# Four heads at a time in the value products of a fused decoder layer, with score products two groups ahead

### What is the reference?

```python
q, k, v = split_heads(rope(x @ Wq.T)), split_heads(rope(x @ Wk.T)), split_heads(x @ Wv.T)
q_feat, k_feat = elu(q) + 1, elu(k) + 1
mem_out = (q_feat @ (k_feat^T v)) / (q_feat . sum(k_feat))
attn = softmax(q k^T / sqrt(16)) @ v                      # 256 x 256 per head, 16 heads, 4 batches
x = layernorm(x + (g * mem_out + (1 - g) * attn) @ Wo.T)
x = layernorm(x + sigmoid(gate) * cross_attention(rmsnorm(x), ctx))   # 64 masked context tokens
x = layernorm(x + moe(x))   # 64 experts, top 8, capacity 64, inner size 96, gated MLP
```

### What was edited?

`weighted(q)` now does four heads, one per 32-column group, for two groups of scores at a time; it is called four times and not eight. `probs_more`, carved out of `early`, gives four buffers of probabilities. `second(6)` and `second(7)` are issued before the cross-attention's row sums and products, and the exponentials come earlier in ScalarE's order, ahead of the copies that stood before them. The copy of attention's first half to `att_f` comes between the exponentials of groups 6 and 7. The middle part of the next batch's split operands (`middle_part`) now comes after the last exponential. The room is taken from the weights' ring: RING goes from 8 to 7, LATE from 11 to 12.

```diff
-RING = 8
-LATE = 11
+RING = 7
+LATE = 12
+        probs_more = carve([2, 2, NT, T])
...
+        def probs_of(g):
+            return (probs, probs_more)[g % 4 // 2][:, g % 2]
...
-            s2_mm=GRP, s2_exp=GRP, av_mm=GRP, ...
+            s2_mm=GRP, s2_exp=GRP, av_mm=GRP // 2, ...
...
                 def exp_group(g):
                     need(act, "s2_mm", a, g + 1)
-                    if g >= 2:
-                        need(act, "av_mm", a, g - 1)
-                    nc.scalar.activation(probs[:, g % 2].rearrange("p a k t -> p (a k t)"), slot[g % 2][:], ACT.Exp,
+                    if g >= 4:
+                        need(act, "av_mm", a, (g - 4) // 2 + 1)
+                    nc.scalar.activation(probs_of(g).rearrange("p a k t -> p (a k t)"), slot[g % 2][:], ACT.Exp,
...
+                def attention_moved(half):
+                    need(act, "av_mm", a, 2 * (half + 1))
+                    nc.scalar.activation(att_f[:, 2 * half:2 * half + 2].rearrange("p g t -> p (g t)"), O[:, half, :],
+                                         ACT.Copy).then_inc(S["att_ev"], 1)
...
                     exp_group(0)
                     exp_group(1)
                     if b is not None:
                         context_weights_exp(1)
-                        context_turned(0)
+                    exp_group(2)
+                if b is not None:
+                    context_turned(0)
+                if a is not None:
+                    exp_group(3)
                 if b is not None:
                     context_turned(1)
-                    if a is None:
-                        weight_sums_moved()
                 if c is not None:
                     high_part()
                 if a is not None:
-                    exp_group(2)
+                    exp_group(4)
+                    exp_group(5)
                 if c is not None:
                     features_exp()
...
                 if a is not None:
-                    exp_group(3)
-                    if b is not None:
-                        weight_sums_moved()
+                    exp_group(6)
+                    attention_moved(0)
+                if b is not None:
+                    weight_sums_moved()
+                if a is not None:
+                    exp_group(7)
                 if c is not None:
                     middle_part()
                 if a is not None:
-                    exp_group(4)
-                if a is not None:
-                    exp_group(5)
-                    exp_group(6)
-                    for i in range(2):
-                        if i == 1:
-                            exp_group(7)
-                        ...
+                    attention_moved(1)
...
-                def weighted(g):
+                def weighted(q):
...
-                    need(pe, "s2_exp", a, g + 1)
+                    need(pe, "s2_exp", a, 2 * q + 2)
                     for k in range(NT):
-                        for i in range(2):
-                            h = 2 * g + i
-                            r, q = h % HG, h // HG
-                            m = mm(O[r * VW:(r + 1) * VW, ...], vaug[:, k, h, :],
-                                   probs[:, g % 2, i, k, :], k == 0, k == NT - 1)
+                        for r in range(HG):
+                            m = mm(O[r * VW:(r + 1) * VW, ...], vaug[:, k, q * HG + r, :],
+                                   probs_of(2 * q + r // 2)[:, r % 2, k, :], k == 0, k == NT - 1)
...
                     second(2)
                 if b is not None:
                     context_turned(0)
+                if a is not None:
+                    second(3)
+                if b is not None:
                     context_turned(1)
                 if a is not None:
                     weighted(0)
-                if a is not None:
+                    second(4)
+                    second(5)
                     weighted(1)
-                    second(3)
+                    second(6)
+                    second(7)
                 if b is not None:
                     weight_sums_turned()
                     context_weighted(0)
                     context_weighted(1)
                 if a is not None:
                     weighted(2)
-                    second(4)
+                if b is not None:
+                    context_out()
+                if a is not None:
+                    attention_turned(0)
                     weighted(3)
-                    second(5)
-                if a is not None:
-                    weighted(4)
-                if b is not None:
-                    context_out()
-                if a is not None:
-                    second(6)
-                    weighted(5)
-                    second(7)
-                    weighted(6)
-                    attention_turned(0)
-                    weighted(7)
                     attention_turned(1).then_inc(S["att_mm"], 1)
```

More of the change, by code:

```diff
@@ L221, in build @@
         frstd, fshift = flat[:, 8 * TILES:9 * TILES], flat[:, 9 * TILES:10 * TILES]
-        fin_base = [32 * len(range(t, PAIRS - LATE, RING)) for t in range(TILES)]
+        fin_base = [32 * len(range(t, PAIRS - LATE, RING)) if t < RING else 0 for t in range(TILES)]
         SA = ps("SA", [P, 1024])
@@ L246, in build @@
             mem_mm=1, memory=1, lin_mm=1, s1_mm=GRP, s1_max=GRP, nmax_hi=1, nmax_lo=1, nmax_mm=1, nmax_rows=2, nmax_rows2=2,
-            s2_mm=GRP, s2_exp=GRP, av_mm=GRP, att_ev=2, att_mm=1, r_lin=2, r_att=2, mix=2, mixed=1, mixed_mm=1, mixed_ev=1, o_mm=1,
+            s2_mm=GRP, s2_exp=GRP, av_mm=GRP // 2, att_ev=2, att_mm=1, r_lin=2, r_att=2, mix=2, mixed=1, mixed_mm=1, mixed_ev=1, o_mm=1,
             res1=1, stats=4, mv=4, var=4, rstd=2, x1=2, x1_mm=1, x1_ev=1,
@@ L262, in build @@
             S[n] = ctx.enter_context(nc.semaphore(n))
-        S["gu"] = [ctx.enter_context(nc.semaphore(f"gu_in{r}")) for r in range(RING)]
+        S["gu"] = [ctx.enter_context(nc.semaphore(f"gu_in{r}")) for r in range(max(RING, TILES))]
         S["gath"] = [ctx.enter_context(nc.semaphore(f"gathered{r}")) for r in range(GRING)]
@@ L611, in iteration @@
                 if a is not None:
-                    exp_group(4)
-                if a is not None:
-                    exp_group(5)
-                    exp_group(6)
-                    for i in range(2):
-                        if i == 1:
-                            exp_group(7)
-                        need(act, "av_mm", a, (i + 1) * GRP // 2)
-                        nc.scalar.activation(att_f[:, 2 * i:2 * i + 2].rearrange("p g t -> p (g t)"), O[:, i, :],
-                                             ACT.Copy).then_inc(S["att_ev"], 1)
+                    attention_moved(1)
                 if b is not None:
@@ L1141, in second @@
                     m.then_inc(S["s2_mm"], 1)
-                def weighted(g):
-                    if g == 0:
+                def weighted(q):
+                    if q == 0:
                         need(pe, "mix", a, 1)
@@ L1148, in weighted @@
                             need(pe, "rot", c)
-                    need(pe, "s2_exp", a, g + 1)
+                    need(pe, "s2_exp", a, 2 * q + 2)
                     for k in range(NT):
-                        for i in range(2):
-                            h = 2 * g + i
-                            r, q = h % HG, h // HG
-                            m = mm(O[r * VW:(r + 1) * VW, q // 2, (q % 2) * T:(q % 2 + 1) * T], vaug[:, k, h, :],
-                                   probs[:, g % 2, i, k, :], k == 0, k == NT - 1)
+                        for r in range(HG):
+                            m = mm(O[r * VW:(r + 1) * VW, q // 2, (q % 2) * T:(q % 2 + 1) * T], vaug[:, k, q * HG + r, :],
+                                   probs_of(2 * q + r // 2)[:, r % 2, k, :], k == 0, k == NT - 1)
                     m.then_inc(S["av_mm"], 1)
@@ L1159, in attention_turned @@
                     need(pe, "att_ev", a, half + 1)
+                    if half == 0:
+                        need(pe, "s2_exp", a, GRP - 1)
                     for t in range(NT):
@@ L1346, in iteration @@
                     weighted(2)
-                    second(4)
-                    weighted(3)
-                    second(5)
-                if a is not None:
-                    weighted(4)
                 if b is not None:
@@ L1354, in iteration @@
                 if a is not None:
-                    second(6)
-                    weighted(5)
-                    second(7)
-                    weighted(6)
                     attention_turned(0)
-                    weighted(7)
+                    weighted(3)
                     attention_turned(1).then_inc(S["att_mm"], 1)
```

### Where does the old version spend its time?

One profiled execution on the slowest core, in us unless ns is written; L12 is line 12 of the kernel. 1 busy time (PEld: TensorE's weight loads), 2 busy tenths in 40 slices (PEclk: granted clock), 3 DMA queues, 4 the chain that ended last, 5 costly groups with the idle time before them and its releaser, 6 DMA issues.

```text
span 418.4 us, 5202 instructions
## 1 busy us (share of the span) xinstructions
PE 276.1 (66%) x1680; PEld 169.7 (41%) x1680; DVE 229.5 (55%) x519; ACT 131.5 (31%) x230; POOL 163.8 (39%) x165
## 2 busy tenths in 40 slices
PE   4638667689598598697787969620079999870000
PEld 3525524556356365356434554410035555430000
DVE  0737551387926668736775275460047777550393
ACT  5400354115743007751137420510014434240022
POOL 2310030300220873403770018727705568488073
PEclk9986869969989779999699988875559999995555
DMA  7799996991009531049320029930059998965892
GB/s 255 181 154 342 358 386 95 184 354 41 1 2 134 141 137 65 2 60 156 111 76 2 2 80 312 295 80 8 1 174 280 320 249 166 299 79 69 254 390 71
DMA packets 47261, 66.61 MB, mean 159 GB/s; under 512 B 5979, under 2 KB 33241, under 8 KB 47234
## 3 DMA queue, kind: packets, MB, share of 16 engines
q1 hardware_dynamic: 39120, 56.52, 50.0%
q0 software_dynamic: 7680, 9.47, 11.1%
q10 hardware_dynamic: 434, 0.27, 0.2%
HBM read 36.45 MB, written 28.75 MB: 156 GB/s over the span
## 4 chain that ended last, share of the span: by engine, by line
PE 33%; DMA 22%; DVE 20%; issue 11%; SPq 5%; POOL 5%; ACT 3%; POOLq 0%; DVEq 0%; ACTq 0%
PE M L1046 14%; DMA acc_d<-xp_t,idx_out 12%; PE O L1046 8%; DMA early<-early 6%; PE SA L1046 4%; SPq L338 3%; PE SB L1046 3%; DVE nmax L757 3%; POOL xin_d L446 3%; DMA router_sb<-router 2%; DVE xmax L748 2%; DVE early L1006 1%; DVE xp L750 1%; DMA early<-acc_d 1%; DVE early L1012 1%
## 5 line engine op out<-in xcount | busy, mean ns | idle before, releaser
L446 POOL DMA_INDIRECT xin_d<-row,idx_slot x64 | 62.9, 984 | 24.7 <-issue 18.8
L484 POOL DMA_INDIRECT acc_d<-xp_t,idx_out x32 | 49.4, 1543 | 34.6 <-DVE idx_out L982 13.9
L466 POOL TENSOR_TENSOR early<-early 128x1024 f32<-128x1024 f32 x4 | 8.5, 2126 | 80.7 <-ACT early L535 80.7
L1046 PE MATMUL O<-probs,early 128*32 128x256 f32 x256 | 32.3, 408 | 3.2 <-issue 1.9
L1046 PE MATMUL SA<-early 96*128 96x256 bf16 (+1 forms) x128 | 23.5, 316 | 13.6 <-DMA early<-early 6.9
L1046 PE MATMUL SB<-early 96*128 96x256 bf16 (+1 forms) x128 | 22.8, 309 | 6.4 <-DVE nmax L757 5.9
L1396 PE MATMUL O<-con,probs 128*128 128x128 f32 x40 | 9.5, 328 | 26.0 <-DMA probs<-xin_d 26.0
L757 DVE TENSOR_REDUCE nmax<-SA 128x4 f32<-128x1024 f32 x16 | 19.5, 1217 | 12.7 <-PE SA L1046 12.7
L757 DVE TENSOR_REDUCE nmax<-SB 128x4 f32<-128x1024 f32 x16 | 19.5, 1219 | 11.0 <-PE SB L1046 11.0
L653 ACT ACTIVATE xp<-M 128x96 f32<-128x96 f32 x32 | 8.0, 249 | 49.0 <-PE M L1046 48.9
L1046 PEld LDWEIGHTS SA<-early 96*128 96x128 bf16 (+1 forms) x128 | 12.6, 111 | 24.3 <-DMA early<-early 7.6
(11 more groups left out here) (199 smaller groups left out, 631.1 us busy)
## 6 DMA issues: line engine op xcount, KB each, us to landing
gu_sb<-wgu SPq DMA_DIRECT2D x21, 384.0 KB, 7.5
acc_d<-zeros SPq DMA_DIRECT2D x3, 2176.0 KB, 18.9
early<-early SPq DMA_DIRECT2D x48, 128.0 KB, 5.6
early<-acc_d SPq DMA_DIRECT2D x24, 256.0 KB, 5.9
xin_d<-zeros SPq DMA_DIRECT2D x1, 5136.0 KB, 23.4
early<-wgu SPq DMA_DIRECT2D x11, 384.0 KB, 9.6
wd_sb<-wd SPq DMA_DIRECT2D x21, 192.0 KB, 8.5
probs<-xin_d SPq DMA_DIRECT2D x20, 160.5 KB, 4.6
```

The costliest lines, as they stand in the source:

```text
L446: nc.gpsimd.indirect_dma_start(xin_d, bass.IndirectOffsetOnAxis(ap=idx_slot[:, t, k:k + 1], axis=0), row[:, t, :], None, bounds_check=SLOT ...
L466: nc.gpsimd.tensor_tensor(rest[:], qk[:], parts[:, :, 0], ALU.subtract).then_inc(S["rest_r"], 1)
L484: nc.gpsimd.indirect_dma_start(acc_d[p % CHAINS], bass.IndirectOffsetOnAxis(ap=idx_out[:, p:p + 1], axis=0), yw[:, p % YRING, :], None, bo ...
L1046: return nc.tensor.matmul(o, l, r, start=start, stop=stop)
```

### How fast was the old version?

| | before |
|---|---|
| median of 3 runs | 424.09 us (419.0 to 426.2) |
| profiled execution, its own time | 420.24 us |
| its span | 418.4 us |
| mean granted TensorE clock | 0.84 |
| TensorE matmul busy | 276.1 us (66%) |
| VectorE busy | 229.5 us (55%) |
| ScalarE busy | 131.5 us (31%) |
| GpSimd busy | 163.8 us (39%) |
| value products' group (L1046, O, 128*32) busy | 32.3 us |
| exponentials of the scores (L525), both slots | 32 of about 1,022 ns |

### What was expected?

It took TensorE's order as the chain, with ScalarE becoming the pace, and at a=0 DMA issues and a copy. Four times 5 us, 20 us, less 3 us gave 17 us: 407 us, range 399 to 416.

### Did it help?

Run time went down by 4.9%.

| | before | after |
|---|---|---|
| median of 10 runs each | 424.02 us (419.0 to 426.87) | 403.81 us (398.03 to 405.19) |
| ratio, 95% interval | | 0.951 (0.944 to 0.958) |
| span of the profiled execution | 418.4 us | 401.1 us |
| TensorE busy | 276.1 us | 269.6 us |
| value products | 28 stretches, 32.3 us | 16 calls of about 1.07 us, 17 us |

What follows compares the result with a forecast made beforehand.

Steps and rivals of the forecast that it cites:

- Four heads for the price of two: Value products: a four-head call costs what a two-head call costs, 1.06 us, saving about 3 us of TensorE per iteration.
- The wait ahead of the cross-attention's row sums: TensorE at a=1: later score groups fill its 2.98 us idle; last turn near 122 us, about 5 us gained per full iteration.
- Iteration a=0: Last score group, then twelve DMA issues and a copy, form the chain; the group comes some 6 us earlier, gaining about 5 us.
- Iteration a=2: Counted as a full iteration like a=1, with TensorE's order as the chain: about 5 us gained.
- Iteration a=3: The iteration with no next batch: about 5 us gained, the same as each full iteration.
- the 3 us that had been taken off for losses elsewhere: Deduction from the 20 us sum: 3 us for waits that move into VectorE and the router's tail.
- The experts' phase stays: Experts' phase: its time stays, with one pair moved from ring to late room.
- The way to the other side: Delayed copies push router and operand copies back as far as products gain, gaps bring TensorE half clock: about 426 us.

### Why was the prediction right?

The time was 403.81 us where 407 us was forecast; the direction and two of the mechanisms were right, and the closeness of the sum is in part luck. Of the 20.2 us between the medians 17.3 us show in the profiled spans, and two later sets gave 17 and 18 us. The main cause is the order: the score groups ahead of the cross-attention's row sums take TensorE's wait away and free the next batch's operand tiles earlier. With four-head value calls and four buffers but the old order, the kernel took 415.78 us against 419.85 us before, and 402.95 us in the new order, in the same set of runs: the four-head calls alone gave 4 us and the order added 13 us, of which 2 us stand in the experts' phase and are not its doing. The four-head calls are the second cause. With the new order but calls of two heads kept apart by other work, the kernel took 412.04 us: 8 us gained without them and 9 us more with them. Either half alone gives less than half of the gain; they pay in full only together.

Below, iteration a is the one whose self-attention works on batch a, and its stretch runs from VectorE's first row maximum of that batch to the first of the next batch. A turn is a group of transposes on TensorE.

**Four heads for the price of two: right.** The prediction read this from two adjacent two-head calls that took 1.08 us together. Sixteen calls of 1.07 us replaced the 32.3 us of value products. It was not the interleaving in the inner loop: with the products issued pair by pair inside the call the kernel took 402.95 us, the same. The Trainium skill, "TensorEngine Tiling (Array Packing)", section Key Properties, says that "Different tiles can execute LdWeights and Matmul in parallel"; these traces agree, with 1.06 us for two column groups and 1.07 us for four, and add that the four need only be neighbours in the queue.

**The wait ahead of the cross-attention's row sums: right.** The prediction let score groups that stood behind it fill TensorE's wait there. It was 2.98 us at a=1 before, is gone after, and is 3.00 us with the old order put back. The time from the start of the first exponential to the start of the last turn fell from 24.6 to 17.7 us. The prediction put 5 us on a=1; its stretch gained 6.8 us (59.0 to 52.2). Some 1.6 us of that are clock: behind the wait the kernel before was granted 0.53 from 113.74 to 117.10 us, and the x16 there and the x8 behind it took 1.77 and 1.93 us, where after an x16 takes 1.07 us at a granted clock of 1.00.

```profile
113.74 1.77 PE L1046 MATMUL M<-xp_t,xv_blk 128*32 128x256 f32 x16
```

The wait alone does not bring the low clock: with the old order put back, the same x16 behind a wait of 3.00 us took 1.07 us at 1.00. So a part of this gain is luck of the clock, and so may be a part of the 1.9 us that the stretch gained with four-head calls in the old order. Why the clock fell in the one case and not in the other stays open.

**Iteration a=0: 5 us forecast and 5.0 us measured, the mechanism right but not alone.** The prediction took twelve DMA issues and a copy that wait for the last score group as the chain, and they are. They began 6.8 us earlier (59.7 and not 66.55 us), but the twelve issues then took 10.8 us and not 7.7, and the last copy 6.3 us and not 7.9. With four-head calls in the old order the stretch already fell from 43.2 to 39.0 us, by a shorter chain through the value products; two value calls that took 1.92 us each at a granted clock of 0.50 in the kernel before are a part of that. The new order took it to 36.5 to 38.2 us in three traces. So much of the gain at a=0 came with the four-head calls, and 0.8 to 2.5 us with the order.

**Iteration a=2: the size right, the reason missed.** The prediction took it for a second a=1. Its trace says otherwise: the same twelve issues and a copy of 7.90 us, until 197.86 us, were the chain there too; with four-head calls in the old order this stretch stayed at 57.5 us, against 57.3 us before and 52.0 us after. The chain of the kernel before at a=2:

```profile
189.96 7.90 DMA early<-early
197.86 0.05 issue
197.91 0.62 PE SA L1046 x4
```

In the kernel after the copies are released 32.6 us after batch 2's first maximum and not 41.6 us, and they drop off the chain, which runs through `memory`. That gave 5.3 us. Starting these copies later in the kernel after, with no instruction of TensorE or ScalarE moved, cost 7.6 us in the median and 5.4 us in the span, 2.3 us of it at a=2.

**Iteration a=3: the term that failed.** Forecast 5 us, measured 0.4 us from batch 3's first maximum to the last `idx_slot` (82.8 to 82.4). The prediction gave a=3 the gain of a full iteration. But in the kernel before TensorE had no wait ahead of the row sums there (their turn starts at 226.94 us, right behind a score group), so only the value products were left: from the start of the maxima's turn to the start of the last turn the time fell from 21.8 to 19.0 us. Behind it, the projections and the router gave back 0.6 us, and the last cross-attention 2.1 us: from the last batch's `res` to `idx_slot` it took 33.9 us before and 36.0 us after. In these two traces TensorE's clock accounts for that: its scores took 5.5 us before (254.27 to 259.73), at a granted clock of 1.00, and 7.1 us after (234.16 to 241.25), at 0.76, and the turn of the row sums with the products behind it took 2.5 us at 1.00 and 3.8 us at 0.55; the rest was 0.9 us shorter. One pair of the same products, on TensorE's timeline of each:

```profile
255.61 1.12 PE L1046 MATMUL M<-xk_blk,xq_f 128*128 128x512 f32 x2
```

```profile
234.16 1.13 PE L1052 MATMUL M<-xk_blk,xq_f 128*128 128x512 f32 x2 [1.59 <-POOL xk_blk L463]
...
235.53 1.88 PE L1052 MATMUL M<-xk_blk,xq_f 128*128 128x512 f32 x2
```

These products take 1.13 us at a granted clock of 1.00 (2.4 GHz) and 1.88 us at 0.57, most of the time at 1.2 GHz. The Trainium skill, "TensorE: Matmul & The Clock Gate", Part 1, says that "the default state is throttled, and activity releases the throttle". The trace of the kernel after agrees in that the low clock follows an idle stretch of 1.59 us; but with the old order put back, 1.58 us of idle time stood in the same place, and the granted clock stayed at 1.00.

Nor is the clock the only limit there. In the kernel with the copies started later, the same scores ran at a granted clock of 1.00, and the last cross-attention still took 35.7 us; with the old order, again at 1.00, it took 35.2 us. In both the chain goes through GpSimd's sixteen row scatters of batch 2, one every 1.28 us, and the landing of the last one, for which VectorE's next write to `row` waited 3.10 and 2.65 us:

```profile
256.18 5.82 DMA xin_d<-row,idx_slot
```

So a full clock would, by these two kernels, have returned only some 0.3 to 0.8 of the 2.1 us, an estimate. In the kernel before that write needed no wait at 26.7 us after the scatters' `idx_slot`; in those two it could start only 28.7 and 28.1 us after it. Why the landing takes longer in them, and whether the change does it, stays open: in every kernel with four buffers the last cross-attention took 35.2 to 36.0 us, and 33.9 us in the one trace of the kernel before.

The sum came out near because the 3 us that had been taken off for losses elsewhere, and the surplus of 1.8 us at a=1, made up for the 4.6 us that a=3 fell short: 17 us forecast, 17.3 us in the spans. The other 3 us between the medians of the first set show neither in the spans nor in the later sets.

**The experts' phase stays: right within the noise of single traces.** With one pair of weights moved from the ring to `early`, the last stretch took 137.1 us before and 137.2 us after; in the other traces with the same move it took 137.4 to 139.3 us.

**The way to the other side did not come about.** It was that late copies of row sums and middle parts and a half clock would eat the gain. The row sums' copy came late at a=1 (110.2 us, 1.5 us behind the turn), but cost TensorE only 0.43 us. The half clock did come in the last cross-attention, as told above.

### What carries over to other kernels?

When an engine's queue is reordered, look for everything that its instructions release, not for the next engine alone: here letting a dozen DMA copies go 5 to 6.5 us later, with nothing moved on TensorE or ScalarE, cost 5.4 us in the span, where the whole gain was 17. Products in different column groups shared the array here when they were neighbours in the queue (1.08 us for four heads, 1.06 us for two with other work between), so bring small calls together, and do not let a full-width product stand between them; and price a change iteration by iteration, since the first and the last of a software pipeline have other chains than the middle.

### What did the runs show of the hardware that had not been expected?

Twelve DMA issues of SyncE's queue took 7.7 us when they began at 66.55 us, and 10.8 us when they began at 59.7 us, single ones up to 1.77 us against about 0.60 us; the slices of 50 to 60 us of the kernel after show 386 GB/s of other transfers, zero fills of 2,176 KB issued earlier on the same queue. Over all traces the time falls with the start: 11.8 us from 58.7 us (the kernel after, run again), 11.9 from 59.9 (pair by pair inside the call), 10.2 from 61.7 (calls split), 8.1 from 63.7 (copies later) and 8.1 from 65.1 us (old order). So an earlier start into the busy DMA queue was partly paid back in the issues themselves: 6.8 us earlier became 5.0 us in the stretch. That the fills are the cause was not tested apart.
